# G ahead of the value tiles in an attention block's start, with the bias replication in the warm-up and four loads held

### Which function is being tuned?

```
x: (8, 1024, 256);  W: (768, 256);  b: (768,)
qkv = x @ W.T + b;  q, k, v = split(qkv)
attn = softmax(q @ k.T / 256, axis=1)          # over the query rows
y = layernorm(x + attn @ v)
t(w) = clip(round(w / mean|w|), -1, 1)
h = gelu(y @ t(W1).T + b1);  out = layernorm(y + h @ t(W2).T + b2)
```

### Which lines change?

The first half of G is computed ahead of the value tiles, in 24 products of 256 columns (piece by piece of x^T) instead of 12 of 512. The two high parts of M come from two engines, k=0 from ScalarE and k=1 from VectorE. The value tiles 0 to 3 follow G. The bias replication moves into the warm-up, which has five products instead of six, and the three keep-busy products are gone. On VectorE, the low parts of M come first and the copies for the value tiles later, after G's low half. The absolute sum of the first ternary weight is reduced after the first row maximum, and its total stands between the two halves of score tile 1. The second piece of x^T is loaded ahead of v's weights, and the loads of the ternary weights, x and the constants are issued when x^T's first piece has landed.

```diff
--- before.py
+++ after.py
@@ -149,7 +149,7 @@
         out_stored = sem("out_stored")
         const_set, bqk_set, dot_set = sem("const_set"), sem("bqk_set"), sem("dot_set")
         m_psum, bias_psum, dot_psum = sem("m_psum"), sem("bias_psum"), sem("dot_psum")
-        m_hi_set, m_lo_set = sem("m_hi_set"), sem("m_lo_set")
+        m_hi_act, m_hi_dve, m_lo_set = sem("m_hi_act"), sem("m_hi_dve"), sem("m_lo_set")
         wv_hi_set, wv_lo_set, wb_hi_set, wb_lo_set, bias_set = sem("wv_hi_set"), sem("wv_lo_set"), sem("wb_hi_set"), sem("wb_lo_set"), sem("bias_set")
         sign_set, abs_set, abs_summed, abs_psum = sem("sign_set"), sem("abs_set"), sem("abs_summed"), sem("abs_psum")
         scale_set, cut_set, tern_set = sem("scale_set"), sem("cut_set"), sem("tern_set")
@@ -193,9 +193,11 @@
             for f in range(DC):
                 sp.dma_start(wqk[:, f, :], w_qk[f, :, :]).then_inc(wqk_loaded[f], 16)
             load_piece(0)
+            load_piece(1)
             sp.dma_start(wv_raw[:], w_v).then_inc(wv_loaded, 16)
-            load_piece(1)
             load_piece(2)
+            sp.wait_ge(xt_loaded[0], 16)
             sp.dma_start(tern_raw[:, W1, :], w1_t.rearrange("p a b -> p (a b)")).then_inc(tern_loaded[W1], 16)
             sp.dma_start(tern_raw[:, W2, :], w2_t.rearrange("p a b -> p (a b)")).then_inc(tern_loaded[W2], 16)
             for h in range(NH):
@@ -230,6 +232,9 @@
                 pe.wait_ge(const_set, 1)
                 keep_busy(WARM_UP)
+                pe.wait_ge(bv_loaded, 16)
+                products(ps_bv, [(ones[0:1, :], bv_row[:])]).then_inc(bv_psum, 1)
                 for f in range(DC):
                     pe.wait_ge(wqk_loaded[f], 16)
                     for c in range(DC):
@@ -237,9 +242,6 @@
                                                 start=f == 0, stop=f == DC - 1)
                 last.then_inc(m_psum, 1)
-                pe.wait_ge(bv_loaded, 16)
-                products(ps_bv, [(ones[0:1, :], bv_row[:])]).then_inc(bv_psum, 1)
-                keep_busy(UNTIL_VALUES)
                 for c in range(DC):
                     last = products(ps_bias[:, c, :], [(wq[:, f, c * P:(c + 1) * P], bq_bk[:, f, :])
                                                        for f in range(DC)])
@@ -277,42 +279,68 @@
                 products(ps_v[j], [(xt_hi[:, k, rows_j], wv_lo[:, k, :]) for k in range(DC)],
                          start=False).then_inc(v_psum, 1)
+            def first_g():
+                def m_columns(c):
+                    return slice(c * P, (c + 1) * P)
+                for n in range(2):
+                    a, b = PIECES[n]
+                    pe.wait_ge(xt_hi_set, n + 1)
+                    for k in (1, 0):
+                        pe.wait_ge([m_hi_act, m_hi_dve][k], 1)
+                        for c in range(DC):
+                            nc.tensor.matmul(ps_g[c][:, a:b], m_hi[:, k, m_columns(c)], xt_hi[:, k, a:b],
+                                             start=n == 0 and k == 1, stop=False)
+                    for k in (1, 0):
+                        pe.wait_ge(m_lo_set, DC - k)
+                        for c in range(DC):
+                            nc.tensor.matmul(ps_g[c][:, a:b], m_lo[:, k, m_columns(c)], xt_hi[:, k, a:b],
+                                             start=False, stop=False)
+                for n in range(2):
+                    a, b = PIECES[n]
+                    pe.wait_ge(xt_lo_set, n + 1)
+                    for c in range(DC):
+                        last = products(ps_g[c][:, a:b], [(m_hi[:, k, m_columns(c)], xt_lo[:, k, a:b]) for k in range(DC)],
+                                        start=False, stop=n == 1)
+                        if n == 1:
+                            last.then_inc(g_psum, 1)
             def g_unit(u):
                 half, c = u // DC, u % DC
                 pe.wait_ge(xt_hi_set, pieces_for((half + 1) * HALF))
-                if half:
-                    pe.wait_ge(v_taken, TPH + c)
+                pe.wait_ge(v_taken, TPH + c)
                 columns = slice(half * HALF, (half + 1) * HALF)
                 m_c = slice(c * P, (c + 1) * P)
-                for k in range(DC):
-                    if u == 0:
-                        pe.wait_ge(m_hi_set, k + 1)
-                    nc.tensor.matmul(ps_g[u], m_hi[:, k, m_c], xt_hi[:, k, columns], start=k == 0, stop=False)
-                for k in range(DC):
-                    if u == 0:
-                        pe.wait_ge(m_lo_set, k + 1)
-                    nc.tensor.matmul(ps_g[u], m_lo[:, k, m_c], xt_hi[:, k, columns], start=False, stop=False)
+                products(ps_g[u], [(part[:, k, m_c], xt_hi[:, k, columns]) for part in (m_hi, m_lo) for k in range(DC)],
+                         stop=False)
                 pe.wait_ge(xt_lo_set, pieces_for((half + 1) * HALF))
                 products(ps_g[u], [(m_hi[:, k, m_c], xt_lo[:, k, columns]) for k in range(DC)],
                          start=False).then_inc(g_psum, 1)
+            def score_half(j, half):
+                rows_j = slice(j * P, (j + 1) * P)
+                if half == 0:
+                    if j % TPH == 0:
+                        pe.wait_ge(g_lo_set, DC * (j // TPH + 1))
+                    if j == 0:
+                        pe.wait_ge(xt_lo_set, len(PIECES))
+                    if j == 1:
+                        pe.wait_ge(v_taken, 4)
+                    if j >= SCORE_PAIRS:
+                        pe.wait_ge(exp_done, j - SCORE_PAIRS + 1)
+                columns = slice(half * HALF, (half + 1) * HALF)
+                last = products(ps_scores(j)[:, half, :], [t for k in range(DC) for t in split_terms(
+                    g_hi[:, k, rows_j], g_lo[:, k, rows_j], xt_hi[:, k, columns], xt_lo[:, k, columns])])
+                if half == NH - 1:
+                    last.then_inc(s_psum, 1)
             def scores(j):
-                rows_j = slice(j * P, (j + 1) * P)
-                if j % TPH == 0:
-                    pe.wait_ge(g_lo_set, DC * (j // TPH + 1))
-                if j == 0:
-                    pe.wait_ge(xt_lo_set, len(PIECES))
-                if j == 1:
-                    pe.wait_ge(v_taken, 4)
-                if j >= SCORE_PAIRS:
-                    pe.wait_ge(exp_done, j - SCORE_PAIRS + 1)
                 for half in range(NH):
-                    columns = slice(half * HALF, (half + 1) * HALF)
-                    last = products(ps_scores(j)[:, half, :], [t for k in range(DC) for t in split_terms(
-                        g_hi[:, k, rows_j], g_lo[:, k, rows_j], xt_hi[:, k, columns], xt_lo[:, k, columns])])
-                last.then_inc(s_psum, 1)
+                    score_half(j, half)
             def totals(n):
@@ -410,11 +438,11 @@
                     up(u)
             setup()
-            values(0); values(1)
-            g_unit(0); g_unit(1)
-            values(2); values(3)
+            first_g()
+            for j in range(TPH):
+                values(j)
             scores(0)
-            totals(W1); scores(1)
+            score_half(1, 0); totals(W1); score_half(1, 1)
             values(4); g_unit(2); scores(2)
             g_unit(3); values(5); scores(3)
             scores(4)
@@ -445,13 +473,12 @@
             def setup():
                 act.dma_start(bv_row[:], v_row).then_inc(bv_loaded, 16)
                 xt_high(0)
+                act.wait_ge(wb_lo_set, 1)
+                nc.scalar.activation(m_hi[:, 0, :], ps_m[:, 0, 0:D], ACT.Copy, scale=SCALE).then_inc(m_hi_act, 1)
+                xt_high(1)
                 act.wait_ge(wv_loaded, 16)
                 nc.scalar.activation(wv_hi[:, :, 0:D], wv_raw[:], ACT.Copy).then_inc(wv_hi_set, 1)
-                act.wait_ge(wb_lo_set, 1)
-                for k in range(DC):
-                    nc.scalar.activation(m_hi[:, k, :], ps_m[:, k, 0:D], ACT.Copy, scale=SCALE).then_inc(m_hi_set, 1)
-                xt_high(1)
                 xt_high(2)
             def sign(n):
@@ -597,22 +624,23 @@
                 dve.wait_ge(wb_hi_set, 1)
                 nc.vector.scalar_tensor_tensor(wv_lo[:, :, D:DV], ps_m[:, :, D:D + 2], SCALE,
                                                wv_hi[:, :, D:DV].bitcast(F32), ALU.mult, ALU.subtract).then_inc(wb_lo_set, 1)
-                xt_low(0)
-                dve.wait_ge(bv_psum, 1)
-                nc.vector.tensor_copy(v_bias[:, 0:D], ps_bv).then_inc(bv_set, 1)
-                dve.wait_ge(wv_hi_set, 1)
-                nc.vector.tensor_tensor(wv_lo[:, :, 0:D], wv_raw[:], wv_hi[:, :, 0:D].bitcast(F32),
-                                        ALU.subtract).then_inc(wv_lo_set, 1)
-                for k in range(DC):
-                    dve.wait_ge(m_hi_set, k + 1)
+                nc.vector.tensor_scalar(m_hi[:, 1, :], ps_m[:, 1, 0:D], SCALE, None, ALU.mult).then_inc(m_hi_dve, 1)
+                for k, m_high in ((1, m_hi_dve), (0, m_hi_act)):
+                    dve.wait_ge(m_high, 1)
```

(18 more changed lines are left out.)

### What does the profiler show before the change?

One profiled execution on the slowest core, in us unless ns is written; L12 is line 12 of the kernel. 1 busy time (PEld: TensorE's weight loads), 2 busy tenths in 40 slices (PEclk: granted clock), 3 DMA queues, 4 the chain that ended last, 5 costly groups with the idle time before them and its releaser, 6 DMA issues.

```text
span 104.2 us, 1603 instructions; the slowest of 8 cores (102.9 to 104.2 us)
## 1 busy us (share of the span) xinstructions
PE 97.6 (94%) x546; PEld 84.4 (81%) x546; DVE 78.9 (76%) x169; ACT 60.0 (58%) x101; POOL 34.0 (33%) x64
## 2 busy tenths in 40 slices
PE   5899999999999999999999999999999999999910
PEld 5769887888888888888887889788888988999900
DVE  1019763688899999999889976979879769676760
ACT  4026479599993997977900515347998466822000
POOL 0000000006332334533832836963291250314330
PEclk9999999999999999999999999999999999999996
DMA  3889999700000000000000000000000002001022
GB/s 55 273 246 290 332 310 203 288 0 0 0 3 0 0 0 3 6 0 0 0 0 0 0 0 6 3 0 0 0 0 0 0 6 98 2 3 67 34 101 101
DMA packets 2314, 6.33 MB, mean 61 GB/s; under 512 B 257, under 2 KB 642, under 8 KB 2050
## 3 DMA queue, kind: packets, MB, share of 16 engines
q1 hardware_dynamic: 2304, 6.23, 19.6%
q10 hardware_dynamic: 2, 0.00, 0.0%
HBM read 5.18 MB, written 1.05 MB: 60 GB/s over the span
## 4 chain that ended last, share of the span: by engine, by line
PE 77%; DVE 7%; POOL 5%; DMA 3%; issue 3%; ACT 1%; POOLq 1%; DVEq 0%; ACTq 0%
PE psum L217 58%; PE psum L351 7%; POOL rstd L830 3%; PE psum L350 3%; DMA wqk<-in_w_qk 3%; PE psum L236 3%; PE psum L295 2%; PE psum L291 2%; DVE stats L694 1%; DVE x L690 1%; DVE x1t_lo L717 1%; DVE x L680 1%; PE psum L347 1%; PE psum L373 1%; POOL shift L834 1%
## 5 line engine op out<-in xcount | busy, mean ns | idle before, releaser
L351 PE MATMUL psum<-v_hl,p_hi 128*128 128x512 f32 x56 | 20.0, 395 | 0.0
L816 POOL TENSOR_TENSOR v_scaled<-v_f,p_rsum 128x256 f32<-128x256 f32 x8 | 6.9, 859 | 27.2 <-DVE p_rsum L667 26.7
L350 PE MATMUL psum<-v_hl,p_lo 128*128 128x256 f32 x56 | 15.7, 280 | 0.0
L495 ACT ACTIVATE x<-x,shift,rstd 128x256 f32<-128x256 f32 x10 | 6.0, 600 | 16.4 <-POOL shift L834 16.4
L512 ACT ACTIVATE p_f<-psum,column 128x512 f32<-128x512 f32 x16 | 10.8, 690 | 4.1 <-PE psum L217 4.1
L217 PE MATMUL psum<-xt_hi,g_lo 128*128 128x512 f32 x32 | 12.8, 400 | 0.2 <-DVE g_lo L629 0.2
L217 PE MATMUL psum<-xt_hi,g_hi 128*128 128x512 f32 x32 | 12.5, 392 | 0.0
L217 PE MATMUL psum<-xt_lo,g_hi 128*128 128x512 f32 x32 | 12.5, 390 | 0.0
L351 PEld LDWEIGHTS psum<-v_hl,p_hi 128*128 128x128 f32 x56 | 10.5, 188 | 2.1
L830 POOL TENSOR_TENSOR rstd<-mean_var,neg_half 128x1 f32<-128x1 f32 x16 | 10.1, 633 | 5.9 <-DVE mean_var L698 5.9
L480 ACT ACTIVATE p_f<-psum,s_bias 128x1024 f32<-128x1024 f32 x8 | 8.9, 1114 | 5.3 <-DVE s_bias L662 5.0
(11 more groups left out here) (97 smaller groups left out, 226.8 us busy)
## 6 DMA issues: line engine op xcount, KB each, us to landing
tern_raw<-in_w_t SPq DMA_DIRECT2D x2, 1024.0 KB, 11.5
x<-in_x SPq DMA_DIRECT2D x2, 512.0 KB, 14.8
out<-x SPq DMA_DIRECT2D x3, 256.0 KB, 2.4
wqk<-in_w_qk SPq DMA_DIRECT2D x2, 257.0 KB, 3.5
p_f<-in_x_t SPq DMA_DIRECT2D x2, 256.0 KB, 5.6
p_f<-in_x_t SPq DMA_DIRECT2D x1, 512.0 KB, 8.0
wv_raw<-in_w_v SPq DMA_DIRECT2D x1, 256.0 KB, 5.7
out<-x SPq DMA_DIRECT2D x2, 128.0 KB, 2.0
```

The lines of the kernel that those rows point to most:

```text
L350: nc.tensor.matmul(*low, start=False, stop=False)
L351: last = nc.tensor.matmul(*high, start=False, stop=j == TILES - 1)
L816: nc.gpsimd.tensor_tensor(v_scaled[:], v_f[:, j, 0:D], p_rsum[:, j:j + 1].broadcast_to([P, D]), ALU.mult).then_inc(v_scaled_set, 1)
```

### How long did it take before?

| What | us |
|---|---|
| Device time, two runs | 105.97 and 108.02 (median 107.0) |
| Profiled execution, device time | 106.05 |
| Its span, slowest core (core 2) | 104.2 |
| Spans of the eight cores | 102.9 to 104.2 |
| TensorE busy in the span | 97.6 (94%) |
| VectorE busy | 78.9 (76%) |
| ScalarE busy | 60.0 (58%) |
| GpSimd busy | 34.0 (33%) |

### What was expected?

TensorE was taken to bound the kernel. First scores at 14.9 us against 15.89 gain 1.0 us; with 0.2 to 0.3 given back, about 0.8 net off 106.05 gives 105.2 us, range 104.3 to 106.3.

### Did it help?

The edit cost 2.4% of the run time.

The changed kernel takes 108.91 us (median of 11 launches, 107.92 to 109.0); the kernel before, measured beside it, takes 106.16 us (median of 10 launches, 105.96 to 108.02). The ratio of the means, with the seven launches of the kernel before up to 106.63 us, is 1.0239 with a 95% interval of 1.0202 to 1.0275: slower by 2.4%, where 105.2 us was forecast. In some launches of the experiments further down (13 of the 15 of the three kernels that turn out to have the fastest cores, 3 of the 20 of the kernel before beside them) a die ran at a granted clock of about 0.83, with cores of 113 us and more; those cores are not counted, a launch is called whole when all its cores count, and the experiments are read mostly by core.

The account below looks back on a forecast made before the run.

Parts of the forecast that it names:

- The replication moves into a warm-up that has to wait for the weights anyway.: TensorE's warm-up before M: the bias replication goes there, where the weights are awaited anyway, with no cost counted.
- The 1.33 us that leave the place behind M: TensorE between M's end at 7.42 us and the bias products at 8.75: replication and keep-busy products leave, 1.33 us.
- The sum of TensorE's work: TensorE after M: bias and dot products 1.03 us, G 3.06, four value tiles 3.06; first score product at 14.57 us.
- the 14.9 us that I forecast: Start of the first score product: 14.57 us by TensorE's work, counted as 14.9 for VectorE's queue, against 15.89 before.
- VectorE's low half of G: Ahead of the scores: VectorE gets a tight queue before G's low half, so 14.9 us is counted instead of 14.57.
- the 0.8 us that I gave: Whole kernel: net gain of about 0.8 us, from 1.0 us at the first scores less what is given back.
- The stall at the first total: Score tiles: first ternary weight's sum follows the row maximum; sum, hand-offs and possible late weights can cost 0.2 to 0.3 us.
- The slower side: Held weights land about 2 us late, ScalarE's sums and sign delay the first exponential: 106.9 us, slower by 0.8%.

### Why was the prediction wrong?

**The cause.** The kernel became slower, 108.91 against 106.16 us, because the bias replication, a product whose weight tile is one row high, was put into TensorE's warm-up. TensorE then stayed at its lower clock level, 1.2 GHz, through the product M, on seven of eight profiled cores to its end (four products of 256 columns take 0.85 us there and 0.49 us at full pace). Half the cores missed the rise behind M as well (46 of 96 were late, with spans of 105.7 to 107.2 us against 103.6 for the rest; in the profiled launch they rose at 13 to 14 us, the others at 8 to 9 us), and the slowest core sets the time. Two kernels show it that differ only in the height of two products in the warm-up, with the replication behind M in both: with one row high, 15 of 30 cores were late (105.5 us or more) and launches took 110.2 us; with all 128 rows, one of 32 was late, and the two launches that can be compared took 105.32 us and, with the late core, 108.63. A third full-height product, run beside the one-row kernel on the same chip, made M start at 4.63 us on seven of eight cores, as late as with one-row products, and none of 26 cores was late, so it is not the late start. And the kernel before with nothing changed but the replication moved, in place of one warm-up product, took 110.3 to 110.4 us in five of seven launches, against one of ten over 110 us without the move.

**"The replication moves into a warm-up that has to wait for the weights anyway."** This is the step that failed: it puts the replication's cost in its new place at nothing. I took the warm-up for idle time that can hold any work. Its work was what the clock rose on: before, all eight cores of the profiled launch were at full pace by the end of M; afterwards the earliest was at about 8 us. Score tile 0, forecast to start at 14.9 us, started at 17.3 to 17.8 us on the four late cores and at 15.0 to 15.4 on the others. The replication also was not free as work: it took 1.15 us in the warm-up (3.48 to 4.63), in place of one product of the warm-up, and M's start moved from 3.77 to 4.25 us on the eight cores to 4.63.

**The 1.33 us that leave the place behind M.** The replication and the keep-busy products left it, but 0.77 us of the 1.33, the keep-busy products (7.98 to 8.75), had a use. Once the replication had moved the rise from inside M to behind it, they would have carried most cores over: put back alone, with the replication still in the warm-up, they brought the late cores from 46 of 96 to 2 of 34. They cost 0.9 us on the cores that are not late (104.5 against 103.6), and two launches took 110.23 and 106.98 us, so they are no cure. I counted them as pure gain and did not ask what the two-column bias products, left alone behind M, would do to the clock.

**The sum of TensorE's work.** The counts were right at the upper level. On a core that was at full pace, bias and dot products took 1.14 us (1.03 expected), G in 24 products 2.93 us (3.06) and four value tiles 2.88 us (3.06). With the replication behind M and two full-height products in the warm-up, score tile 0 started at 14.0 to 15.2 us, around the 14.9 us that I forecast, though not by my sum alone: M, which I took to end at 7.42 us, ended there between 6.1 and 7.6 us with the moment at which the clock rose, and the replication still came behind it. TensorE waited 0.57 and 0.60 us for VectorE's low half of G, the reason that I gave, on two of eight cores. The change's order is worth about the 0.8 us that I gave: in the three kernels that keep it but have nothing one row high in the warm-up, the cores that are not late had medians of 103.1 to 103.3 us against 103.8 to 103.9 before. Their one launch without a late core took 105.32 us, against a forecast of 105.2 and 105.94 to 107.13 us in seven such launches of the kernel before; a single launch proves no gain.

**The stall at the first total.** I gave 0.2 to 0.3 us for what the later sum of the first ternary weight costs. The weight load for its total waited 0.44 us, the score products around it lay 0.3 us further apart (0.97 against 0.68 us), and the stretch of scores became 0.2 us longer (28.40 against 28.20 us): right.

**The slower side.** As the way to a slower kernel I named ternary weights that, held back, land late, at 106.9 us. The three kernels with the new order, the held loads and nothing one row high in the warm-up had the fastest cores of all. The held loads and the new order are therefore not the cause; what the hold gains or costs alone was not tried.

**The two clock levels.** A product of 256 columns takes 0.21 us before a core's rise and 0.12 us after it. The Trainium skill (TensorE: Matmul & The Clock Gate, Part 1: The HAM clock gate) says that TensorE has two effective clocks, 1.2 and 2.4 GHz, that the lower one is the default and that activity releases it. The traces agree: in the changed kernel every core starts at the lower level and rises, some at 8 to 9 us and some at 13 to 14. In the runs here the activity of one-row products released it less than that of full-height ones, with 15 of 30 cores late against 1 of 32.

Open: how the share of late cores depends on the exact length of the warm-up, whether a warm-up with the replication's place left empty would do the same, and why late cores rise at about 17 us, and take 108 us rather than 106, in the kernels with more work between M and G (the keep-busy products or the replication there), where those of the changed kernel rise at 13 to 14.

### What carries over to other kernels?

The products ahead of the first real work are not free room: do not put a product with few rows into the warm-up, and where the clock may not have risen by its end, keep full-height products ahead of the small ones. On several cores, look at every core's spans and at the pace of equal products, not at one core: a step that makes each core late one time in two makes nearly every launch of eight late. When such a change loses, put full-height products back in the spot first; here that left a gain of 0.5 to 0.8 us by core (103.1 to 103.3 against 103.8 to 103.9). A gain in the time of whole launches is not shown: only two launches of these kernels can be compared, at 105.32 and 108.63 us.

### What did the runs show that I had not expected?

- Before TensorE's first rise the granted clock in the profile reads 1.00 although products run at the lower level (10 products against 17 in the same 1.70 us). After a fall it does read 0.50. The pace of equal products is the sure sign.
- A product one row high counts as busy in the profile (1.22 us for two passes of 256 columns), but hardly for the clock's rise: 15 of 30 cores late against 1 of 32.
- In a wait of 1.67 us just after the two-column products, once TensorE was at the upper level, the granted clock fell to 0.50 (from 8.9 us on TensorE was idle, and by 10.0 us it had fallen); that core took 107.5 us, the three beside it 102.8 to 103.0.
- The kernel before has late cores too, 14 of 154, one of them at 109.3 us with a granted clock of 0.999. None of them was profiled, so what made them late is open.
